# Loads, key and value projection and second normalisation of a fused embedding and attention kernel: order of work changed at both ends

## The diff under test

The weights of keys and values are loaded first and the second columns ahead of the first rows; the bias row is loaded ahead of the ids. Tile 0 is projected with centred weights like the others. Near the end the text tile (index 2) goes first through the output projection, its copy, transpose and statistics; the statistics and the power run per tile, and the low-rank product runs over 128 and then 136 columns. Two residual products stand in other places between the numerators.

```diff
+Y_ORDER = [2, 0, 1]
+Y_OF = {t: i for i, t in enumerate(Y_ORDER)}
...
-        IMG_COLS, TXT_COLS = slice(0, OWN_IMG), slice(OWN_IMG, N2)
-        p_txt, root_txt = ps[:, R_BANK[0], 0:OWN_TXT], ps[:, R_BANK[1], 0:OWN_TXT]
+        FIRST_COLS, LAST_COLS = slice(0, P), slice(P, N2)
+        p_first, p_last = ps[:, P_BANK, FIRST_COLS], ps[:, R_BANK[2], LAST_COLS]
+        root_first, root_last = ps[:, ROOT_BANK, FIRST_COLS], ps[:, R_BANK[0], LAST_COLS]
...
+            sp.dma_start(kvw[:], kv_w).then_inc(kv_in, 16)
             sp.dma_start(tokw[:], tok_w).then_inc(tok_in, 16)
             load_cols(0)
-            sp.dma_start(kvw[:], kv_w).then_inc(kv_in, 16)
+            load_cols(1)
             load_rows(0)
-            load_cols(1)
             load_rows(1)
...
-            rstd2(P, slice(0, 2), 1)
-            rstd2(OWN_TXT, slice(2, 3), 2)
+            for t in Y_ORDER:
+                r = ROWS2[t]
+                pool.wait_ge(var2_ready, Y_OF[t] + 1)
+                nc.gpsimd.tensor_tensor(rs2[0:r, t:t + 1], ve2[0:r, t:t + 1], mhalf[0:r, 0:1], ALU.pow).then_inc(rstd2_ready, 1)
...
-            act.dma_start(ids[:], ids_in_dram).then_inc(ids_in, 16)
             act.wait_ge(row_cleared, 1)
             act.dma_start(brow[0:1, :], kv_b).then_inc(row_in, 16)
             act.dma_start(idn[:], ident).then_inc(idn_in, 16)
+            act.dma_start(ids[:], ids_in_dram).then_inc(ids_in, 16)
...
+            copy_y(2)
             copy_y(0)
             copy_y(1)
-            copy_y(2)
+            place_y(2)
             place_y(0)
             place_y(1)
-            place_y(2)
...
             add_halves(wkv_sum, wkv_raw, kv_in, wkv_added)
+            text_ids()
+            centre(0)
+            centre(1)
+            image_statistics(0)
             logits(0)
             weights(0)
-            image_statistics(0)
             scales(0)
-            centre(0)
-            centre(1)
             image_statistics(1)
             scaled(0)
-            mean_rows()
+            project(("kv", 0))
+            project(("kv", 1))
             logits(1)
-            project(("kv", 0))
             weights(1)
             scales(1)
-            project(("kv", 1))
             scaled(1)
...
-            statistics2([0, 1])
-            statistics2([2])
+            for t in Y_ORDER:
+                statistics2(t)
...
-            scale_p(IMG_COLS, ps[:, ROOT_BANK, IMG_COLS], 1)
-            scale_p(TXT_COLS, root_txt, 2)
+            scale_p(FIRST_COLS, root_first, 1)
+            scale_p(LAST_COLS, root_last, 2)
...
-            keep_busy(11 * P)
+            keep_busy(10 * P)
             spread_bias()
-            keep_busy(4 * P)
-            hidden(0)
             keep_busy(2 * P)
-            energies(0)
-            project(0)
             pe.wait_ge(warm_set, 1)
             mean_of(wkv_sum, wkv_added, ps[:, MEAN_BANK, 0:2 * D]).then_inc(mean_done, 1)
+            hidden(0)
+            project(0)
+            energies(0)
+            project(1)
             hidden(1)
-            project(1)
+            project(2)
             energies(1)
-            project(2)
             pe.wait_ge(idn_in, 16)
             turn(0)
+            turn(1)
             hidden(2)
-            turn(1)
             project(3)
             score(0)
...
             turn_sums(0, 1)
-            residual(0)
             turn_sums(1, 0)
             pe.wait_ge(kvs_den_ready, 1)
             normalisers(0)
             normalisers(1)
             pe.wait_ge(kvs_num_ready, 1)
             numerators(0)
-            numerators(1)
+            residual(0)
             pe.wait_ge(u1_centred, KD)
             residual(1)
+            numerators(1)
             pe.wait_ge(kvm_ready, 2)
             residual(2)
...
             project_out(2, 0)
+            project_out(2, 1)
             project_out(0, 1)
             project_out(1, 1)
-            project_out(2, 1)
...
+            turn_y(2)
             turn_y(0)
             turn_y(1)
-            turn_y(2)
-            low_rank(0)
-            low_rank(1)
-            low_rank(2)
-            spread_root(0)
-            spread_root(1)
             spread_root(2)
+            low_rank(FIRST_COLS, p_first, Y_OF[0] + 1)
+            spread_root(0).then_inc(root_done, 1)
+            low_rank(LAST_COLS, p_last, TILES2)
+            spread_root(1).then_inc(root_done, 1)
```

More of the change, by code:

```diff
@@ L38 @@
 NORM_EPS = 1e-5
-RAW_TILES = [0]
 CHUNK_TILES = [[0, 1], [2, 3], [4, 5], [6, 7]]
@@ L142, in build @@
         wkv_sum = sb("wkv_sum", [P, 2 * D])
-        mean_part = sb("mean_part", [P, 2])
-        mean_row = sb("mean_row", [P, 2 * D])
         wq_sum = sb("wq_sum", [P, D])
@@ L408, in _ @@
             sum_k(8)
-            def rstd2(r, cols, done):
-                pool.wait_ge(var2_ready, done)
-                nc.gpsimd.tensor_tensor(rs2[0:r, cols], ve2[0:r, cols], mhalf[0:r, 0:cols.stop - cols.start], ALU.pow).then_inc(rstd2_ready, 1)
-            rstd2(P, slice(0, 2), 1)
-            rstd2(OWN_TXT, slice(2, 3), 2)
+            for t in Y_ORDER:
+                r = ROWS2[t]
+                pool.wait_ge(var2_ready, Y_OF[t] + 1)
+                nc.gpsimd.tensor_tensor(rs2[0:r, t:t + 1], ve2[0:r, t:t + 1], mhalf[0:r, 0:1], ALU.pow).then_inc(rstd2_ready, 1)
             for t in range(TILES2):
-                pool.wait_ge(y_copied, t + 1)
+                pool.wait_ge(y_copied, Y_OF[t] + 1)
                 nc.gpsimd.tensor_tensor(yb[:, t, :], y2[:, t, :], b2r, ALU.add).then_inc(yb_ready, 1)
@@ L515, in copy_y @@
             def copy_y(t):
-                act.wait_ge(wo_done, t + 1)
+                act.wait_ge(wo_done, Y_OF[t] + 1)
                 nc.scalar.activation(y2[:, t, :], ps[:, R_BANK[t], 0:D], ACT.Copy).then_inc(y_copied, 1)
             def place_y(t):
-                act.wait_ge(y_turned, t + 1)
+                act.wait_ge(y_turned, Y_OF[t] + 1)
                 r = ROWS2[t]
@@ L526, in copy_p @@
                 nc.scalar.activation(p_raw[:, cols], source, ACT.Copy).then_inc(p_copied, 1)
+            copy_y(2)
             copy_y(0)
             copy_y(1)
-            copy_y(2)
+            place_y(2)
             place_y(0)
             place_y(1)
-            place_y(2)
-            copy_p(IMG_COLS, ps[:, P_BANK, IMG_COLS], 1)
-            copy_p(TXT_COLS, p_txt, 2)
+            copy_p(FIRST_COLS, p_first, 1)
+            copy_p(LAST_COLS, p_last, 2)
             act.wait_ge(rest_in, 16)
@@ L553, in _, with text_ids @@
             nc.vector.memset(brow[:], 0.0).then_inc(row_cleared, 1)
[L554 to L562, removed]
+            def text_ids():
+                f, c0, ok, le = (idf[:, i:i + 1] for i in range(4))
+                dve.wait_ge(ids_in, 16)
+                then(nc.vector.tensor_copy(f, ids[:]))
+                then(nc.vector.tensor_scalar(c0, f, 0.0, float(VOCAB - 1), ALU.max, ALU.min))
+                nc.vector.tensor_copy(idu[:], c0).then_inc(ids_safe, 1)
+                nc.vector.tensor_scalar(le, f, float(VOCAB - 1), None, ALU.is_le)
+                then(nc.vector.tensor_scalar(ok, f, 0.0, None, ALU.is_ge))
+                nc.vector.tensor_tensor(wt[:, TXT_COL], ok, le, ALU.mult)
             def add_halves(dst, raw, loaded, added):
@@ L624, in scaled @@
                 then(nc.vector.tensor_tensor(sc[:, cols], rs[:, cols], wt[:, cols], ALU.mult))
[L626 to L635, removed]
             def project(e):
@@ L641, in project @@
                 if kind == "kv":
-                    ins = nc.vector.scalar_tensor_tensor(out=kvt[:, g, :], in0=ps[:, bank, 0:2 * D], scalar=sc[:, g:g + 1],
-                                                         in1=mean_row[:] if g in RAW_TILES else bkv[:], op0=ALU.mult, op1=ALU.add)
+                    if g == 0:
+                        dve.wait_ge(bias_ready, 1)
+                    ins = nc.vector.scalar_tensor_tensor(out=kvt[:, g, :], in0=ps[:, bank, 0:2 * D], scalar=sc[:, g:g + 1], in1=bkv[:],
+                                                         op0=ALU.mult, op1=ALU.add)
                 elif kind == "q":
@@ L761, in rows2, with statistics2 @@
                 return slice(0, ROWS2[t])
[L763 to L772, removed]
-            statistics2([0, 1])
-            statistics2([2])
+            def statistics2(t):
+                r = rows2(t)
+                dve.wait_ge(y_copied, Y_OF[t] + 1)
+                then(nc.vector.bn_stats(st2[r, t, :], y2[r, t, :]))
+                then(nc.vector.bn_aggr(mv2[r, t, :], st2[r, t, :]))
+                nc.vector.tensor_scalar(ve2[r, t:t + 1], mv2[r, t, 1:2], NORM_EPS, None, ALU.add).then_inc(var2_ready, 1)
+            for t in Y_ORDER:
+                statistics2(t)
             def scale_p(cols, root, done):
@@ L853, in project @@
                 for k in range(KD):
[L854 to L859, removed]
+                    pe.wait_ge(centred, k + 1)
```

(25 more changed lines are left out.)

## The computation

```python
# x (2, 1, 1024, 256), x_txt (2, 32); all float32; D = 256, 16 heads of 16, m = 64
h = tanh(x @ W1 + b1); energy = h @ W2 + b2
h = (x * softmax(energy, axis=1)).sum(axis=1)        # axis 1 has length 1: the weight is exp(0)/exp(0)
h = concatenate([h, one_hot(x_txt) @ w], axis=1)     # 1024 image rows, 32 text rows per batch
n = layernorm(h)                                     # (n - mean) / sqrt(var + 1e-5)
q, k, v = n @ Wq.T + bq, n @ Wk.T + bk, n @ Wv.T + bv    # split into heads
phi(t) = (exp(t @ orf.T / 16**0.25 - |t|**2 / 8) + 1e-6) / 8
out = phi(q) @ (phi(k).T @ v) / (phi(q) @ sum(phi(k)))
h = h + out @ Wo.T + bo
n = layernorm(h)
h = h + gelu((n @ U1) @ V1 + b1) @ U2 @ V2 + b2      # rank 64, inner 1024
```

## The kernel as it stood

| what | value |
|---|---|
| median of 3 runs | 80.34 us (80.22 to 80.51) |
| profiled execution, its own time | 80.4 us |
| its span, slowest core (core 4) | 78.2 us |
| spans of the eight cores | 76.3 to 78.2 us |
| PE busy | 70.2 us, 90% |
| DVE busy | 35.0 us, 45% |
| ACT busy | 29.5 us, 38% |
| POOL busy | 27.8 us, 36% |
| chain that ended last | PE 65%, DMA 14%, DVE 7%, ACT 5% |

### One profiled run, no edit

The page is one execution under the profiler, slowest core; times in us unless marked ns, Lnnn a source line. Parts: engine busy times, 40 slices in busy tenths (PEclk is TensorE's granted clock), DMA queues, the critical chain, the costliest instruction groups (busy, mean ns, idle before and its releaser), DMA issues.

```text
span 78.2 us, 1850 instructions; the slowest of 8 cores (76.3 to 78.2 us)
## 1 busy us (share of the span) xinstructions
PE 70.2 (90%) x754; PEld 47.9 (61%) x754; DVE 35.0 (45%) x119; ACT 29.5 (38%) x56; POOL 27.8 (36%) x38
## 2 busy tenths in 40 slices
PE   4999993899997999999899999989998999979870
PEld 4997740655455858566577465767655577966340
DVE  2300359979853277947342032262017875420260
ACT  0703210301615570607313673554554607419300
POOL 7000001200620014049999999996000000880000
DMA  0869879999982000000000000000000000000004
GB/s 0 183 150 260 69 102 304 263 234 289 411 332 97 0 4 8 0 0 0 0 8 0 0 0 0 8 0 4 8 0 0 0 0 0 8 0 0 0 0 138
DMA packets 2810, 5.64 MB, mean 72 GB/s; under 512 B 457, under 2 KB 1233, under 8 KB 2674
## 3 DMA queue, kind: packets, MB, share of 16 engines
q1 hardware_dynamic: 2464, 5.32, 25.5%
q0 software_dynamic: 48, 0.13, 0.6%
q10 hardware_dynamic: 290, 0.07, 0.4%
HBM read 5.25 MB, written 0.27 MB: 71 GB/s over the span
## 4 chain that ended last, share of the span: by engine, by line
PE 65%; DMA 14%; DVE 7%; ACT 5%; issue 3%; SPq 2%; DVEq 0%
DMA xT<-in_xcol 14%; PE ps L859 14%; PE ps L950 8%; PE ps L955 5%; ACT kphi L469 4%; PE ps L1100 3%; PE ps L1151 3%; PE ps L976 3%; PE ps L820 3%; PE ps L875 3%; PE ps L1147 3%; PE ps L1068 3%; PE ps L1044 2%; PE ps L904 2%; PE ps L963 2%
## 5 line engine op out<-in xcount | busy, mean ns | idle before, releaser
L469 ACT ACTIVATE kphi<-ps 128x1024 f32<-128x1024 f32 (+1 forms) x9 | 9.2, 1026 | 14.4 <-PE ps L955 14.4
L859 PE MATMUL ps<-wkv,xT 128*128 128x512 f32 x28 | 13.6, 606 | 0.0
L362 POOL TENSOR_TENSOR rs<-vw,mhalf 128x2 f32<-128x2 f32 (+1 forms) x5 | 3.4, 670 | 27.8 <-DVE vw L618 27.8
L379 POOL TENSOR_TENSOR ksum<-ksum,kphi 128x1024 f32<-128x1024 f32 (+1 forms) x5 | 11.1, 2229 | 0.6
L642 DVE SCALAR_TENSOR_TENSOR kvt<-ps,sc,bkv 128x512 f32<-128x512 f32 x7 | 5.2, 748 | 7.7 <-PE ps L859 6.6
L801 PE MATMUL ps<-ones 128*128 128x128 f32 x34 | 6.6, 368 | 1.0 <-POOL ones L346 1.0
L801 PEld LDWEIGHTS ps<-ones 128*128 128x128 f32 x34 | 6.4, 280 | 1.5 <-POOL ones L346 1.0
L859 PEld LDWEIGHTS ps<-wkv,xT 128*128 128x128 f32 x28 | 4.9, 190 | 3.8 <-issue 3.5
L950 PE MATMUL ps<-orf,ks 32*128 32x128 f32 x128 | 5.8, 295 | 1.1 <-ACT kphi L469 0.6
L950 PEld LDWEIGHTS ps<-orf,ks 32*128 32x128 f32 x128 | 4.3, 185 | 3.7 <-issue 1.8
L411 POOL TENSOR_TENSOR rs<-ve,mhalf 128x2 f32<-128x2 f32 (+1 forms) x2 | 1.2, 631 | 12.7 <-DVE ve L772 12.7
(11 more groups left out here) (139 smaller groups left out, 115.5 us busy)
## 6 DMA issues: line engine op xcount, KB each, us to landing
restw<-in_rest_w SPq DMA_DIRECT2D x1, 1220.0 KB, 10.2
xT<-in_xcol SPq DMA_DIRECT2D x4, 256.0 KB, 8.9
xh<-in_xrow SPq DMA_DIRECT2D x4, 256.0 KB, 9.1
kvw<-in_kv_w SPq DMA_DIRECT2D x1, 512.0 KB, 6.5
qryw<-in_qry_w SPq DMA_DIRECT2D x1, 384.0 KB, 9.1
outw<-in_out_w SPq DMA_DIRECT2D x1, 384.0 KB, 8.3
out<-res SPq DMA_DIRECT2D x2, 128.0 KB
tokw<-in_tok_w SPq DMA_DIRECT2D x1, 129.5 KB, 2.6
```

Source lines behind the costliest of these rows:

```text
L362: nc.gpsimd.tensor_tensor(rs[:, cols], vw[:, 1, cols], mhalf[:, cols], ALU.pow).then_inc(rstd_ready, 1)
L379: nc.gpsimd.tensor_tensor(ksum[0:r], a, kphi[0:r, slot(g), :, :, 0:P], ALU.add).then_inc(ksum_ready, 2 if before == 1 else 1)
L469: nc.scalar.activation(by_pair, ps[0:r, S_BANK:S_BANK + PPH, 0:KD * P].rearrange("p j (k m) -> p j k m", k=KD), ACT.Exp).then_inc(phi_read ...
L859: ins = nc.tensor.matmul(ps[:, rotation_bank(e), 0:2 * D], halves(xT_chunk(CHUNK_OF[g]))[:, k, tile_cols(g)], w[:, k, :], start=k == 0, st ...
```

## A guess before measuring

In the head two cores wait for the second columns; from the first score product TensorE is busy 34.48 of 35.90 us. Sum: 80.34 - 0.5 (head) + 0.25 (tail), or 80.1 us, range 79.2 to 80.9.

## On the chip

Slower: a run takes 4.1% more time than it did.

| | before | after |
|---|---|---|
| median of 4 runs | 80.43 us (80.22 to 81.9) | 84.08 us (83.37 to 84.93) |
| ratio after to before, 95% interval | | 1.0413 (1.0311 to 1.0515) |
| profiled execution, its own time | 80.4 us | 83.48 us |
| span of the slowest core | 78.2 us (core 4) | 81.4 us (core 7) |
| first score product, slowest core | 22.45 us | 24.82 us |

The kernel became slower by 4.1%, where 80.1 us was forecast. The first view to look at is that of the cores of the changed kernel: span and mean granted clock of TensorE.

The account below looks back on a forecast made before the run.

Parts of the forecast that it names:

- The mean and both centred halves are early: Head: after the change the column mean and both centred weight halves come early, and second columns take the first rows' place.
- term of the sum: Whole kernel: 80.34 us before, less 0.5 in the head, plus 0.25 near the end, or 80.1 us.
- Half a microsecond gained in the head: Head: score product starts near 22.3 us on the profiled core, quick-load cores gain up to 0.8; 0.5 us gained taken.
- The tail: Behind the attention sums: projection ends about 0.3 us later than 65.78, up-products start about 0.25 us later than 69.24.
- The rows would land late, near 13.9 us: Head: first rows land about where the columns landed and start the chain; its second eviction ends near 19.4 us against 20.25.
- The strongest way to slower: Head: 512 KB of weights push first rows past 14.5 us on the slowest core, losing 0.3 us; 80.9 us; slower 0.29.
- the 0.15 us that the earlier transposes were to give back: Near the end: first residual (0.43 us) is added to a busy TensorE behind the numerators, less 0.15 for earlier transposes.
- the last of them, near 68.8 us: Near the end: three statistics in series and three powers of 0.62 instead of two; the last root comes near 68.8 us.

## Looking back

### Why the prediction was wrong

**The main cause.** TensorE stood idle in the first 12 us and its granted clock fell to half on two to four of the eight cores in each of six executions (the kernel before had one such core in 3 of 14); the time is that of the slowest. It was idle because VectorE, which works in order, now has the instructions on the text ids ahead of the centring of the weights, and the ids' load, now the third on ScalarE's queue and issued when SyncE's large loads are already in flight, lands 7.7 us after its issue instead of 2.4. Loading the ids first, with all other changes kept, took the kernel from 84.08 us (1.0413 of the time before) to 81.06 us (1.0019, interval 0.9907 to 1.0132), although it kept the 12 warm-up products (17 before) and the new order at the end; one core's clock still fell in two of its four runs, and the other two took 79.87 and 80.44 us. Moving the instructions on the ids behind the centring gave 81.81 us (1.0106, interval 0.9972 to 1.024). That the clock is the larger part is shown by 12 more warm-up products (24 in place of 12) with the wait left in place: 81.37 us (1.0177, interval 1.0107 to 1.0247) and no core under 0.997. By these ratios the clock is worth about 2.4% or 1.9 us (2.7 by the medians). In the trace three pieces of work took 7.21 us on the slowest core and 4.14 on one at the full clock.

**"The mean and both centred halves are early": this step failed.** The mean was early, at 7.16 us. The centred halves were not, since the step overlooked that the diff puts the ids' instructions between the sum of the halves and the centring, and their load behind two others. The centring began at 10.87 us on the slowest core, 3.7 us after the mean. The forecast counted bytes of the large loads and never asked which small one VectorE would stand in front of.

**The clock was no term of the sum.** The forecast took the full clock as given; the kernel before had waited 1.6 us for its columns on core 4 and kept it there. The change dropped 5 of 17 warm-up products and put idle stretches of 1.35 and 2.00 us close together; the projection behind them ran at 0.51. The Trainium skill says in "TensorE: Matmul & The Clock Gate", section "What's actually happening", that the throttled state is the default one and that activity releases it, with 1.2 and 2.4 GHz as the two states. The trace agrees in the levels and in the way back: 0.51 for the 6.4 us behind the idle stretches, of which TensorE was busy for 6.39, and 1.00 in the next 6 us. That the low state is the default one no run here shows; the recorded clock is 1.00 from the start to 9 us.

**Half a microsecond gained in the head: right on the cores at the full clock, and only there.** Core 4, whose clock was full before and after, starts its first scores at 21.60 us instead of 22.45, 0.85 us earlier, in spite of the ids; the other four cores at the full clock gain 0 to 1.24 us. The tail takes most of it back: the span of core 4 is 78.1 us instead of 78.2. With the ids loaded first the eight cores start them at 18.79 to 21.70 us, against 20.58 to 22.45. On the slowest core of the changed kernel it was 24.82 us.

**The rows would land late, near 13.9 us, and begin the chain of statistics and evictions: right in kind, earlier than forecast, and hidden at first.** While TensorE waited for the ids this cost nothing. With the instructions on the ids moved behind the centring, VectorE waited 2.74 us for the first rows on one core, until 12.45 us, and TensorE then ran out of products at 16 us, which again could bring the clock down.

**The strongest way to slower named the wrong load.** The forecast's main case for a slower kernel had the weights push the first rows past 14.5 us, for 80.9 us in all. The rows' statistics began at 12.07 us on the slowest core; the load that was pushed to where it hurt was the half kilobyte of ids.

**The tail: right in kind, too small.** 0.25 us was forecast, 0.71 measured, the same on every core. The first residual product does lose its place in a wait (0.43 us), but the 0.15 us that the earlier transposes were to give back didn't come: the normalisers start 1.66 us after the first key-sum eviction in both kernels. On top of that the same products, in the new order, take 0.34 us more from the normalisers to the output projection (3.83 us with the 0.43 of the moved one, against 3.06), and 0.06 us come back behind it. With the residual products alone put back, in a kernel with 12 more warm-up products in the head, the stretch from the query scores to the up-products fell from 13.90 to 13.22 us, against 13.19 before. The text tile first, with three statistics and three powers in series, costs 0.03 us, where the forecast let the last of them, near 68.8 us, set the delay. Sizes by time are weaker here: the tail's change alone on the kernel before took 82.76 us (1.0255, interval 1.0116 to 1.0395), more than 0.71 us explains, with a core of fallen clock in three of four runs. Whether that was chance stays open; the tail is not the main cause, since the same tail stands in the kernel with the ids loaded first, at 1.0019.

### What to carry to other kernels

When a load is moved ahead, follow every load that it passes to the first instruction that waits for it, the smallest ones too: an engine that works in order stops for half a kilobyte as for half a megabyte. Treat TensorE's idle time in the head as risky beyond its length, since a gap of two or three microseconds may double the time of the work behind it, and on eight cores the time is that of the unluckiest one. Before a product is moved "closer to its use", see whether its old place filled a wait; if so, it was free there.

### What the runs showed of the hardware

The fall of the clock is a matter of the single core and execution: on core 4 of the changed kernel a wait of 2.3 us left it at 1.00, on core 7 waits of 1.35 and 2.00 us with 1.10 us of work between brought it to 0.51 in the same execution. The kernel with 12 more warm-up products, in whose profiled execution TensorE waited 0.64 us at the longest between 1 and 24 us, spread over 0.5 us only.

A tiny load has no short way: issued first, the ids landed after 2.2 to 2.6 us in the kernel before and after 3.4 to 5.3 us with the weights issued at the same moment; issued third on its queue, 1.6 us later, after 5.9 to 8.7 us in the changed kernel (6.9 to 9.5 with their instructions behind the centring). How much of that is the place on the queue and how much of the loads in flight, these runs do not separate. The Trainium skill says in "DMA: Bandwidth & Descriptors", section "Issuing engines are not separate DMA queues", that loads started by different engines run on the same 16 DMA engines and interleave. The traces agree: that ScalarE issued the ids did not spare them a long way while SyncE's loads were in flight.
